# The embedding's weights on ScalarE's DMA queue, the image columns on SyncE's

### Which function is being tuned?

```python
h = einsum('blf,hf->blh', patches(x), tok_W) + tok_b          # the embedding: 768 -> 192
h = concatenate([cls_tok, h], axis=1)                         # 37 tokens per image
h = h + attention(layernorm(h))                               # 12 heads of 64, causal
y = layernorm(h)
p, e = top_k(softmax(y @ gate_w + gate_b), 2)                 # 2 of 8 experts
h = h + sum(p / sum(p) * (gelu(y @ w1[e] + b1[e]) @ w2[e] + b2[e]))
```

### What was edited?

The two loads of `wtok` leave SyncE's queue and are issued by ScalarE ahead of all its work. The semaphore `head_in`, on which both heads counted, becomes two, `head_w` and `head_x`, and TensorE waits for both. The tails keep their semaphores.

```diff
-            head_in, x_in = semb("head_in"), [semb(f"x_in{n}") for n in range(NX)]
+            head_x, head_w, x_in = semb("head_x"), semb("head_w"), [semb(f"x_in{n}") for n in range(NX)]
...
-                sp.dma_start(wtok[:, 0:KH0, :], tok_wt[:, 0:KH0, :]).then_inc(head_in, 16)
-                sp.dma_start(xin[0][:, 0:KH0, :], xt[0, :, 0:KH0, :]).then_inc(head_in, 16)
-                sp.dma_start(wtok[:, KH0:KF, :], tok_wt[:, KH0:KF, :]).then_inc(ld_tokw, 16)
+                sp.dma_start(xin[0][:, 0:KH0, :], xt[0, :, 0:KH0, :]).then_inc(head_x, 16)
                 sp.dma_start(xin[0][:, KH0:KF, :], xt[0, :, KH0:KF, :]).then_inc(x_in[0], 16)
                 sp.dma_start(rowb, row_bias[:, :]).then_inc(ld_rowb, 16)
                 sp.dma_start(ident[:, :], ident_in[:, :]).then_inc(ld_ident, 16)
...
+                act.dma_start(wtok[:, 0:KH0, :], tok_wt[:, 0:KH0, :]).then_inc(head_w, 16)
+                act.dma_start(wtok[:, KH0:KF, :], tok_wt[:, KH0:KF, :]).then_inc(ld_tokw, 16)
                 for s in range(NT + 2):
...
                     if t == 0:
-                        pe.wait_ge(head_in, 32)
+                        pe.wait_ge(head_x, 16)
+                        pe.wait_ge(head_w, 16)
```

### What did one profiled run look like?

The page is one execution under the profiler, slowest core; times in us unless marked ns, Lnnn a source line. Parts: engine busy times, 40 slices in busy tenths (PEclk is TensorE's granted clock), DMA queues, the critical chain, the costliest instruction groups (busy, mean ns, idle before and its releaser), DMA issues.

```text
span 572.9 us, 13123 instructions
## 1 busy us (share of the span) xinstructions
PE 538.8 (94%) x4345; PEld 513.2 (90%) x4346; DVE 373.8 (65%) x1105; ACT 245.9 (43%) x555; POOL 181.2 (32%) x207
## 2 busy tenths in 40 slices
PE   5999879999999999999999979979999999999991
PEld 4999778999999999999999868879999999999991
DVE  1797586687778778798877985744455555444440
ACT  0353344555564555555566643223333333333330
POOL 5332100113324142341414244634333333333332
PEclk9999989999999999999999979979999999999996
DMA  8853064001001010160105512333332222332321
GB/s 301 241 192 124 2 142 89 7 7 32 22 25 32 7 32 10 28 245 21 32 7 155 231 47 37 72 66 46 46 47 42 41 41 41 44 46 41 42 32 17
DMA packets 26797, 39.16 MB, mean 68 GB/s; under 512 B 7772, under 2 KB 23418, under 8 KB 25978
## 3 DMA queue, kind: packets, MB, share of 16 engines
q1 hardware_dynamic: 14494, 25.72, 15.5%
q0 software_dynamic: 11968, 8.09, 10.7%
q10 hardware_dynamic: 288, 4.72, 2.2%
HBM read 27.55 MB, written 10.88 MB: 67 GB/s over the span
## 4 chain that ended last, share of the span: by engine, by line
PE 64%; DMA 19%; issue 6%; DVE 6%; ACT 1%; SPq 1%; POOL 1%; POOLq 1%; DVEq 0%
DMA out<-yout,idx 17%; PE bank L1093 12%; PE bank L1069 8%; PE bank L1178 6%; PE bank L1109 6%; PE bank L1163 5%; PE bank L1253 5%; PE bank L1126 4%; PE bank L1151 4%; PE bank L1119 2%; PE bank L1238 1%; PE bank L1228 1%; DVE mx L758 1%; DMA wb<-in_xt 1%; DVE pr L763 1%
## 5 line engine op out<-in xcount | busy, mean ns | idle before, releaser
L472 POOL DMA_INDIRECT out<-yout,idx x44 | 68.1, 1548 | 128.9 <-issue 90.1
L1253 PE MATMUL bank<-w2s,hidt 128*128 x528 | 94.7, 329 | 1.3 <-ACT hidt L594 0.8
L1253 PEld LDWEIGHTS bank<-w2s,hidt 128*128 128x128 f32 x528 | 88.7, 192 | 2.0 <-issue 2.0
L1093 PE MATMUL bank<-xpar,wpq 128*128 128x222 f32 (+1 forms) x660 | 83.9, 281 | 0.6 <-ACT qk L538 0.6
L431 POOL DMA_INDIRECT queue<-xr,sli x44 | 63.2, 1436 | 66.3 <-issue 63.4
L1093 PEld LDWEIGHTS bank<-xpar,wpq 128*128 128x128 f32 (+1 forms) x660 | 77.7, 193 | 2.1 <-ACT qk L538 0.8
L928 DVE TENSOR_TENSOR ysum<-bank,b2s 128x192 f32<-128x192 f32 x44 | 15.7, 357 | 86.7 <-PE bank L1253 86.4
L589 ACT ACTIVATE hid<-bank 128x384 f32<-128x384 f32 x88 | 38.3, 488 | 64.7 <-PE bank L1232 64.7
L538 ACT COPY qk<-bank 128x444 f32<-128x444 f32 x66 | 34.9, 530 | 58.1 <-PE bank L1093 58.1
L1069 PE MATMUL bank<-wb 128*111 128x192 f32 x264 | 49.9, 342 | 6.8 <-DMA wb<-in_xt 6.8
L599 ACT ACTIVATE yout<-ysum,xq 128x192 f32<-128x192 f32 x44 | 20.1, 456 | 76.7 <-DVE ysum L928 76.7
(11 more groups left out here) (187 smaller groups left out, 1061.6 us busy)
## 6 DMA issues: line engine op xcount, KB each, us to landing
wb<-in_xt SPq DMA_DIRECT2D x10, 666.0 KB, 5.4
xq<-queue SPq DMA_DIRECT2D x44, 97.0 KB, 2.0
w1bs<-in_w SPq DMA_DIRECT2D x2, 1536.0 KB, 14.3
w1as<-in_w SPq DMA_DIRECT2D x1, 3072.0 KB, 11.0
w2s<-in_w ACTq DMA_DIRECT2D x1, 2880.0 KB, 10.6
out<-h SPq DMA_DIRECT2D x21, 83.2 KB
w2s<-in_w ACTq DMA_DIRECT2D x1, 1728.0 KB, 6.8
wb<-in_w_qkv SPq DMA_DIRECT2D x1, 1152.0 KB, 10.5
```

What stands on the lines that cost most here:

```text
L472: nc.gpsimd.indirect_dma_start(out=acc[:, :], out_offset=bass.IndirectOffsetOnAxis(idx[u][:, :], 0), in_=yout[u][:, :], in_offset=None, bo ...
L1093: last = mm(bank[b][:, n * W2T:(n + 1) * W2T], wpq[0:rows, w, cols], xp[0:rows, i, x, :], start=(m == 0), stop=(m == len(STEPS) - 1))
L1253: last = mm(bank[y_bank(t)][:, 0:D], hidt[:, k, :], w2_f[:, bass.ds(e * (KH * D) + k * D, D)], start=(k == 0), stop=(k == KH - 1))
```

### How long did it take before?

| | us |
|---|---|
| median of 3 runs | 572.15 |
| lowest and highest | 572.0, 573.71 |
| the profiled execution's own time | 575.36 |
| its span in the profile | 572.9 |
| TensorE busy (PE) | 538.8 (94%) |
| VectorE busy (DVE) | 373.8 (65%) |
| ScalarE busy (ACT) | 245.9 (43%) |
| GpSimd busy (POOL) | 181.2 (32%) |

### What happened to the run time?

New time over old: 0.997, so close to no change.

| | before | after |
|---|---|---|
| median of 20 runs, us | 572.93 | 571.59 |
| lowest and highest, us | 571.58, 574.88 | 569.2, 574.03 |
| the profiled execution's own time, us | 575.36 | 570.2 |
| its span, us | 572.9 | 567.9 |
| TensorE busy, us | 538.8 | 537.4 |

The ratio of after to before is 0.997, with a 95% interval of 0.9957 to 0.9982: faster by 0.2 to 0.4%, 1.0 to 2.5 us. The pair of traces shows 5.0 us, far more than the medians. A second trace of the kernel before, of an execution near the median (572.48 us), stands with the experiments and is the better one to compare with.

What follows compares the result with a forecast made beforehand. TensorE was taken to be bounded by data where the change acts and by its own work after it. The sum was 572.15 - 0.45 = 571.7 us, with a range of 570.5 to 573.0 us.

Steps and rivals of the forecast that it cites:

- the two cases that were given 0.82 and 0.10: Whole kernel's time against before: within 0.3% was given 0.82, faster by over 0.3% was given 0.10.
- Only what moves the 8.46 us moves the end: TensorE's second stretch starts at 8.46 us after a 2.87 us wait; from there the embedding never waits for a DMA.
- The tail waits for bytes, not for its issue: Before the second stretch, the same 1242 KB must land from the same 16 engines, so earlier issue alone does not help.
- The saving at the start: At the DMA ramp, the part where the engines had nothing queued can be saved, estimated at 0.3 to 0.5 us.
- two queues share the same 16 engines: At the first loads, SyncE's and ScalarE's queues draw on the same DMA engines; no bytes are added or removed.
- The rival, that SyncE's next loads push the weights' tail back: At the start, some 300 KB issued 0.94 us sooner slip ahead, costing 0.9 us: 573.0 us; no chance of its own.
- The saving reaches the end: Behind the start, TensorE is 94% busy, so the 0.45 us saved shows in the kernel's time.

### Why was the prediction right in the time and wrong in the size of the gain?

The time, 571.59 us, lies where it was forecast (571.7 us, range 570.5 to 573.0). The gain was forecast as 0.45 us and measured as 1.3 us by the medians, 1.0 to 2.5 us by the interval. That the time came within 0.1 us is luck: the sum started from 572.15 us, the median of 3 runs, where 20 runs gave 572.93, and the base that was 0.8 us low made up for a gain that was 0.9 us small. The ratio of 0.997 stands on the line between the two cases that were given 0.82 and 0.10.

**Main cause.** The loads of the first embedding tile are all issued by 1.69 us instead of 2.61, so the last of their tails lands at 6.3 us instead of 7.8 to 8.3 (in two more traces with the loads as before it landed at 7.6 and 8.2). TensorE starts its second stretch at 6.37 us instead of 8.46 (7.90 in a second trace of the kernel before). That it is the issue time and not the second queue is shown: with both queues but about the old issue times the kernel took 572.99 us against 573.1, ratio 0.9997 (0.998 to 1.0014), and moved 303 GB/s from 3 to 5 us, where the changed kernel moved 401 and the kernel before 226 and 297. With one queue and unsplit loads, all issued by 1.66 us, it moved 415 GB/s and the bytes were there by 6.60 us; TensorE had nothing to do until then, its first 36 matmuls ended at 14.46 us instead of the changed kernel's 12.83, and the kernel took 572.25 us against 572.6, ratio 0.999 (0.9976 to 1.0003).

**"Only what moves the 8.46 us moves the end"** left out the rate at which the work behind that moment runs, which moves the end of the first tiles in the traces; whether it moves the kernel's end is not shown (below). Before, the embedding matmuls took 527 ns each until about 13.5 us and 326 ns from there; after, they fell to 326 ns at about 8.5 us. The pause between the two stretches had shrunk from 2.87 to 0.33 us. With only the pauses filled by matmuls on zeros and the loads as before, the 32 matmuls took 5.42 us instead of 8.0 to 8.2. The length of the pause is not all of it: with both queues but about the old issue times they took 7.12 us behind a pause of 2.21 us. The Trainium skill's page "TensorE: Matmul & The Clock Gate", section "Part 1: The HAM clock gate", says that the array runs at half its clock until it has been busy for a while, and this case's traces agree by the matmuls started in 4.5 us without a pause (14 before, 30 after), though not by their clock column, which reads 1.00 in both. The prediction had no term for this.

**"The tail waits for bytes, not for its issue"** is the step that failed. It took a high busy share of the DMA engines for a fixed rate, so that the same 1242 KB (the four loads) would need the same time but for the start. But from 3 to 5 us the share was 97% while the engines moved 226 GB/s, and 102% while they moved 401. At the handover from heads to tails, 3.35 to 4.1 us, most slices of the kernel before show under 250 GB/s; with the tails issued 0.5 and 0.9 us sooner that hole is gone. It is not the whole cause: with both queues and about the old issue times it was gone as well, and the columns' tail still landed at 7.6 us. Why the engines move fewer bytes while they count as busy, and why an earlier issue changes that, stays open. The saving at the start, put at 0.3 to 0.5 us without a row to size it by, measured 1.5 to 2.1 us at the start of the second stretch and 1.3 us in the time.

**That two queues share the same 16 engines,** so that the second moves nothing faster by itself, was right: 303 GB/s with two queues and about the old issue times, 297 with one. The Trainium skill's page "DMA: Bandwidth & Descriptors", section "Issuing engines are not separate DMA queues", says that issuing from several engines saves only the issue time, which is usually small beside the transfer. These two rates agree with the first half; the measured size goes beyond the second, as 0.9 us of issue brought the last tail 1.5 to 2.0 us sooner.

**The rival, that SyncE's next loads push the weights' tail back,** did not come to pass as a loss: the weights' tail is now the last to land, at 6.3 us, 0.2 us behind the columns' tail, and no later than in the kernel before (7.0 and 6.3 us in its two traces). It gained little or nothing from its earlier issue; the columns' tail gained 1.6 to 2.1 us. The price of this rival was also added up loosely: 300 KB at 338 GB/s are 0.9 us, at half of that rate 1.8, and the 573.0 us leave out the forecast gain of 0.45.

**"The saving reaches the end"** was only partly so. Against the second trace of before, the lead in the traces is 3.2 us when the first 36 matmuls end (16.05 to 12.83), 3.2 at the last embedding matmul, 2.1 at the last matmul of the attention's output and 1.8 at the last of the experts. These are the starts in us of the first and last matmul of the three lines, in the second trace of before:

```profile
L1069 PE MATMUL bank<-wb x264: 323/326/658, 3.9 to 62.7; 128*111 128x192 f32 x132
...
L1178 PE MATMUL bank<-wo,zt x264: 323/326/328, 92.1 to 352.4; 128*111 128x192 f32 x132
L1253 PE MATMUL bank<-w2s,hidt x528: 323/326/430, 348.6 to 558.7; 128*128 x176
```

And in that of after:

```profile
L1071 PE MATMUL bank<-wb x264: 323/326/659, 4.5 to 59.5; 128*111 128x192 f32 x132
...
L1180 PE MATMUL bank<-wo,zt x264: 323/326/328, 89.7 to 350.3; 128*111 128x192 f32 x132
L1255 PE MATMUL bank<-w2s,hidt x528: 323/326/430, 346.5 to 556.9; 128*128 x176
```

From the last embedding matmul to the first matmul of the attention's output before took 29.4 us, after 30.2. In that stretch TensorE pauses where attention starts, and the granted clock then falls. Busy by stretch of the second trace of before, then of after (the clock is the third number from the end):

```profile
68.00:76.00 8.00, 4.42 (x55) 3.40 (x52) 5.44 (x11) 1.79 (x2) 0.00 (x0) 0.93 0.03 6
76.00:84.00 8.00, 7.37 (x57) 7.09 (x56) 6.78 (x11) 4.47 (x8) 0.00 (x0) 0.86 1.02 218
```

```profile
68.00:76.00 8.00, 5.72 (x36) 4.75 (x37) 7.36 (x14) 1.31 (x1) 0.00 (x0) 0.62 0.49 108
76.00:84.00 8.00, 7.95 (x71) 7.65 (x72) 5.73 (x8) 5.35 (x10) 0.00 (x0) 0.96 0.96 200
```

After, the clock averaged 0.79 over these 16 us (0.62 and 0.96), before 0.90: between the two matmuls named, about 0.8 us of the lead goes in this pair of traces. No run isolates that loss.

**What stays open.** How much of the 1.3 us is the earlier arrival and how much the earlier full rate. With the loads as before and the pauses filled, the trace has the same lead as the change (last embedding matmul at 59.8 us, last expert matmul at 556.8), yet its timed runs gave 0.9992 (0.9977 to 1.0006), and that trace is of its fastest execution. With the early loads and the first pause filled they gave 0.9951 (0.9934 to 0.9967). The median spans of the four say the same: 570.4 to 570.6 us before, 570.3 with the pauses filled, 568.75 with the change, 568.6 with the change and the filling. So the timed runs point to the early loads as what counts and show no gain from the full rate alone, though the traces let one expect it; no run explains that. Single executions of one kernel differ by 3 us and more, as much as the whole lead.

### What carries over to other kernels?

At the start of a kernel, count the issues that stand in series ahead of the first bytes needed, and spread them over idle queues: each costs 0.41 to 0.47 us here, and the last load can land later by more than the issue time (1.5 us and more for 0.9). Read the rate (GB/s) and not the busy share before calling a load bound by bandwidth. Compare the length of one matmul before and after a pause, as TensorE may run slowly behind it while the clock column says 1.00, do not take a lead in a trace for a gain before runs confirm it, and take a second trace of the same kernel before explaining a difference under 0.5%.

### What did the runs show of the hardware that was not expected?

- The same embedding matmul took 527 ns for some microseconds after the start or a pause and 326 ns later, with starts 0.32 and 0.16 us apart and a granted clock of 1.00 in the profile throughout.
- The 16 DMA engines showed a share of 97% at 226 GB/s and of 102% at 401 GB/s in the same two microseconds of two kernels.
- In the eight traces of this case the expert stage, from the start of its first to that of its last w2 matmul, took 210.1 to 212.8 us. In the two slowest the granted clock from 370 to 380 us was 0.66 (212.8 us, the changed kernel with the first pause filled) and 0.78 (211.9 us, the first trace of before); in the other six it was 0.83.
